# Slot rows staged during the attention, first stages reordered, and some weights rounded in memory in a recurrent block with routed rows

**Trace summary.** One profiled execution on the slowest core, in us unless ns is written; L12 is line 12 of the kernel. 1 busy time (PEld: TensorE's weight loads), 2 busy tenths in 40 slices (PEclk: granted clock), 3 DMA queues, 4 the chain that ended last, 5 costly groups with the idle time before them and its releaser, 6 DMA issues.

```text
span 2273.5 us, 34226 instructions; the slowest of 8 cores (2184.3 to 2273.5 us)
## 1 busy us (share of the span) xinstructions
PE 1788.8 (79%) x13931; PEld 1095.6 (48%) x13933; DVE 951.3 (42%) x1797; ACT 698.2 (31%) x1355; POOL 232.1 (10%) x373
## 2 busy tenths in 40 slices
PE   1567999999888888667999999999876566676623
PEld 0233444445555554236455545455555466666523
DVE  2546734446777544664223333333343520312223
ACT  1331000001222424554044544545664602021201
POOL 0000000000000110001000000000001011111364
PEclk9789999999999999899999999999989699999866
DMA  8554425226565358889031210300219399999951
GB/s 181 169 156 158 116 47 121 56 56 137 130 134 127 64 112 186 184 178 186 1 75 19 47 20 10 57 10 10 57 31 189 53 171 170 170 180 180 206 135 62
DMA packets 77209, 247.24 MB, mean 109 GB/s; under 512 B 10158, under 2 KB 18350, under 8 KB 73842
## 3 DMA queue, kind: packets, MB, share of 16 engines
q0 software_dynamic: 47520, 166.51, 41.4%
q1 hardware_dynamic: 29524, 78.44, 11.3%
HBM read 378.58 MB, written 22.02 MB: 176 GB/s over the span
## 4 chain that ended last, share of the span: by engine, by line
PE 29%; DMA 19%; DVE 6%; issue 5%; ACT 4%; POOL 1%; SPq 0%; DVEq 0%; ACTq 0%; POOLq 0%
DMA b_ring<-wu 13%; PE ps L1502 10%; PE ps L1498 9%; PE ps L1884 3%; DMA b_xp<-x_all 3%; DMA b_xr<-xs_rows 2%; PE ps L1554 1%; PE ps L874 1%; DVE b_fk L1697 1%; PE ps L1557 1%; PE ps L1577 1%; PE ps L1579 1%; ACT b_xn L1367 1%; DMA b_sv<-s_rows,b_si 1%; DVE b_ta L1841 1%
## 5 line engine op out<-in xcount | busy, mean ns | idle before, releaser
L592 PE MATMUL ps<-b_ring,b_xn 128*128 128x512 bf16 x1664 | 392.6, 397 | 5.3 <-DVE b_kl L659 5.3
L1972 POOL DMA_DIRECT2D b_ring<-wu x289 | 153.4, 538 | 1959.9 <-PE ps L592 498.1
L1654 ACT ACTIVATE b_pb<-ps 128x384 bf16<-128x384 f32 x464 | 219.8, 487 | 274.7 <-PE ps L1557 274.3
L874 PE MATMUL ps<-b_xn,b_ring 128*128 128x256 bf16 (+1 forms) x1536 | 266.8, 329 | 1.5 <-DVE b_v L674 1.5
L592 PEld LDWEIGHTS ps<-b_ring,b_xn 128*128 128x128 bf16 x1664 | 167.5, 102 | 208.0 <-issue 38.6
L1502 PE MATMUL ps<-b_ring,b_xn 128*128 128x512 bf16 x1024 | 249.8, 379 | 19.6 <-DVE b_vg L1723 13.3
L1498 PE MATMUL ps<-b_xn,b_ring 128*128 128x512 bf16 x1024 | 258.1, 379 | 6.2 <-DVE b_fk L1697 4.5
L1884 PE MATMUL ps<-b_h,b_ring 128*128 128x0 bf16 x2048 | 148.2, 232 | 92.8 <-issue 48.9
L1939 DVE TENSOR_TENSOR b_x<-ps,b_x 128x384 f32<-128x384 f32 x128 | 70.9, 557 | 340.1 <-PE ps L1884 285.5
L1884 PE MATMUL ps<-b_x2n,b_ring 128*128 128x0 bf16 x2048 | 144.0, 230 | 75.8 <-DMA b_ring<-wu 49.1
L874 PEld LDWEIGHTS ps<-b_xn,b_ring 128*128 128x128 bf16 x1536 | 150.2, 99 | 94.1 <-issue 2.7
(11 more groups left out here) (204 smaller groups left out, 2192.7 us busy)
## 6 DMA issues: line engine op xcount, KB each, us to landing
b_ring<-wu POOLq DMA_DIRECT2D x289, 512.0 KB
b_xb<-x_all SPq DMA_DIRECT2D x22, 1024.0 KB, 6.6
b_tab<-tabf SPq DMA_DIRECT2D x16, 768.0 KB, 5.8
b_tk<-tabk SPq DMA_DIRECT2D x40, 256.0 KB, 3.7
b_xp<-x_all SPq DMA_DIRECT2D x24, 256.0 KB, 7.5
out_own<-b_yo SPq DMA_DIRECT2D x24, 256.0 KB, 6.5
xn_rows<-b_xt SPq DMA_DIRECT2D x6, 512.0 KB, 4.0
xs_rows<-b_xs SPq DMA_DIRECT2D x4, 768.0 KB, 10.4
```

The lines of the kernel that those rows point to most:

```text
L592: i = pe.matmul(b.ps[n % 4][:], b.xn[:, ct, t * P:(t + 1) * P], w[:, (ct % 4) * 512:(ct % 4) * 512 + 512], start=(ct == 0), stop=(ct == CT ...
L874: i = pe.matmul(ps[:, 0:cw], wt[:, ct * P:(ct + 1) * P], b.xn[:, ct, r.L * P + c0:r.L * P + c0 + cw], start=(ct == 0), stop=(ct == CT - 1))
L1654: act.activation(b.pb[ti % 6][:, 0:cw], b.ps[2 + ti % 2][:, 0:cw], AF.Exp).then_inc(s["ex"], c.up("ex", ti))
L1972: pool.dma_start(out=b.ring[slot][:], in_=d["wu"][src]).then_inc(s[w], c.up(w, key, 16))
```

**Timings so far.**

| | us |
|---|---|
| time, median of three runs (lowest, highest) | 2294.86 (2272.9, 2440.36) |
| profiled execution, its own time | 2275.31 |
| span of core 3, six tiles, the slowest | 2273.5 |
| spans of the ten-tile cores 0, 2, 4, 6 | 2232.4, 2210.7, 2184.3, 2185.0 |
| spans of the six-tile cores 1, 3, 5, 7 | 2270.6, 2273.5, 2239.9, 2250.3 |
| core 3: TensorE busy, share of the span | 1788.8, 79% |
| core 3: weight loads on the chain that ended last | 12.8% |
| core 3: feed-forward begins (first matmuls on the chain) | 1799.6 |
| core 0: matmuls of the last second quarter, first to last start | 1994.6 to 2203.4 |

**Reference program.**

```python
xn = layernorm(x)
s  = retention(xn)            # qkv, rotary, decay mask, group norm, silu gate, projection
d  = argmax(xn @ w_router.T)
out0 = xn + simple_bias
out1 = xn + xn @ w_down.T @ w_up.T
out2 = transformer_layer(xn)  # ln1, causal attention over all rows, wo, ln2, gelu feed-forward
g  = silu(where(d == 0, out0, where(d == 1, out1, out2)))
return x + s * g
```

**Patch.** Six things change. Ahead of their use, GpSimd gathers the slot rows of x and s into a staging tile during the attention, and SyncE writes them to `x_slot` and `s_slot`; in the last quarter SyncE loads them from there in plain transfers, into one x buffer for each group of 512 columns, and the work on the slots is spread over the second units. On six-tile cores 80 feed-forward units are rounded in memory from `wu` to `wf` at points between earlier units, and loaded from `wf`. In S0 the x tiles are loaded ahead of constants, weights after the fourth unit and router rows; the statistics run one tile further ahead, and ten-tile cores have four normalized tiles, not two. In S3 the normalized rows are added on TensorE by a product with the identity, not loaded again and added on VectorE, and the scaling for the attention is put off, its last part into the query stage. In S5 the subtraction and product go two column tiles at a time.

```diff
+        self.rows = [(k, st) for st in range(self.OT) for k in ("x0", "s", "x1")]
+        u = self.umap[("FK", 2)]
+        for i, x in enumerate(self.rows):
+            ex.setdefault(u + i // 2, []).append(("row",) + x)
+        self.early = [U_F1 + u for u in range(128) if u % 8 < 5] if L else []
+        room = []
+        if L:
+            for p in range(1, 4):
+                room += [(("RKT", p, 3), 5), (("RV", p, 3), 3)]
+            room += [(("Q", h), 1) for h in range(0, H, 2)] + [(("G", ct), 1) for ct in range(0, CT, 2)]
+            room += [(("FK", h), 4) for h in (4, 5, 6, 8, 9, 10, 12, 13, 14, 15)]
...
+                ex.setdefault(self.umap[key] + 1, []).append(("cast", i))
...
+        GS = 4 * self.NR
+        self.back = {}
+        for g in range(3):
+            for j in range(1, GS):
+                a, e = (j - 1) * self.OT // (GS - 1), j * self.OT // (GS - 1)
+                i = (g + 1) * GS + j
+                self.back[(i // self.NR, i % self.NR)] = [(g, st) for st in range(a, e)]
...
         stats(0)
+        shift(0)
+        stats(1)
...
                 dve.wait_ge(s["tp"], c.at("tp", (t, 1)))
                 dve.tensor_copy(b.xn[:, 8:16, t * P:(t + 1) * P], ...
+                if t + 1 < r.TT:
+                    shift(t + 1)
+                if t + 2 < r.TT:
+                    stats(t + 2)
...
+                col = (r.L + t) * P
+                for j in range(4):
+                    i = pe.matmul(b.ps[3 + n % 2][:, j * P:(j + 1) * P], b.xn[:, p * 4 + j, col:col + P],
+                                  eye, start=False, stop=(j == 3), skip_group_check=True)
...
+    def norm_due(self, n):
+        r = self.r
+        each = 4 * len(r.all_ch)
+        p, t = divmod(n, r.OT)
+        if p == 0:
+            return CT * (t + 1) // r.OT
+        if p < 4:
+            return CT + (p - 1) * each + each * (t + 1) // r.OT
+        return CT + 3 * each + min(each, (n - 4 * r.OT + 2) // 2)
...
-            sp.dma_start(out=b.xnp[x][:], in_=d["xn_rows"][t * P:(t + 1) * P, p * 512:(p + 1) * 512]
-                         ).then_inc(s["xl%d" % x], c.up("xl%d" % x, ("n", n), 16))
...
+    def sp_s4(self, sp):
+        r, b, d, s, c = self.r, self.b, self.d, self.s, self.c
+        for i, (k, st) in enumerate(r.rows):
+            sp.wait_ge(s["gr" + k[0]], c.at("gr" + k[0], i))
+            if k == "s":
+                sp.dma_start(out=d["s_slot"][st * P:(st + 1) * P, :], in_=b.sts[:]
+                             ).then_inc(s["gws"], c.up("gws", i, 16))
+            else:
+                c0 = int(k[1]) * 1024
+                sp.dma_start(out=d["x_slot"][st * P:(st + 1) * P, c0:c0 + 1024], in_=b.stx[:]
+                             ).then_inc(s["gwx"], c.up("gwx", i, 16))
...
+    def sp_s7(self, sp):
...
+        sp.wait_ge(s["f1"], c.at("f1", (63, r.NR - 1)))
...
+        for g in range(4):
+            if g:
+                sp.wait_ge(s["sl7"], c.at("sl7", (g * 4 - 1, r.NR - 1)))
+            for k, (t0, nt, _, _) in enumerate(r.ranges):
...
+                sp.dma_start(out=b.xo[g][:, t0:t0 + nt, :], in_=xrow[:, t0:t0 + nt, g * 512:(g + 1) * 512]
+                             ).then_inc(s["lx%d" % k], c.up("lx%d" % k, g, 16))
+            for k, (t0, nt, _, _) in enumerate(r.ranges):
+                if g:
+                    sp.wait_ge(s["yb"], c.at("yb", (g - 1) * r.OT + t0 + nt - 1))
+                sp.dma_start(out=b.sv[:, t0:t0 + nt, :], in_=srow[:, t0:t0 + nt, g * 512:(g + 1) * 512]
+                             ).then_inc(s["ls%d" % k], c.up("ls%d" % k, g, 16))
...
-            if u == r.umap[("F2", 3, 10)]:
-                self.pool_fetch(pool, 0)
+            if u == 4:
+
+                pool.wait_ge(s["xn"], c.at("xn", 4))
...
+            if src in r.early:
+                if src == r.early[0]:
+                    pool.wait_ge(s["cast"], c.at("cast", len(r.early) - 1))
+                pool.dma_start(out=b.ring[slot][:], in_=d["wf"][r.early.index(src)]
+                               ).then_inc(s[w], c.up(w, key, 16))
+            else:
+                pool.dma_start(out=b.ring[slot][:], in_=d["wu"][src]).then_inc(s[w], c.up(w, key, 16))
...
         for g in range(4):
             self.pool_store(pool, g)
-            if g < 3:
-                self.pool_fetch(pool, g + 1)
...
+        if x[0] == "cast":
+            pool.dma_start(out=d["wf"][x[1]], in_=d["wu"][r.early[x[1]]]
+                           ).then_inc(s["cast"], c.up("cast", x[1], 16))
+            return
...
+    def pool_row(self, pool, k, st):
+        r, b, d, s, c = self.r, self.b, self.d, self.s, self.c
+        i = r.rows.index((k, st))
+        same = [j for j in range(i) if r.rows[j][0][0] == k[0]]
+        if same:
+            pool.wait_ge(s["gw" + k[0]], c.at("gw" + k[0], same[-1]))
+        else:
+            self.rows_landed(pool)
+            pool.wait_ge(s["an"], c.at("an", len(self.norm_steps()) - 1))
+            pool.wait_ge(s["qe"], c.at("qe", H * r.NR - 1))
...
+            pool.indirect_dma_start(
+                out=b.stx[:], out_offset=None,
+                in_=d["x_all"][0:r.TK, :].rearrange("t (k n) -> (t k) n", n=1024),
+                in_offset=bass.IndirectOffsetOnAxis(ap=b.xi[:, int(k[1]), st:st + 1], axis=0)
+            ).then_inc(s["grx"], c.up("grx", i, 16))
```

More of the change, by code:

```diff
@@ L409, in __init__ @@
         xt = m.top
-        self.xt = [m.new(f"xt{i}", [P, C], BF16) for i in range(2)]
+        self.xt = [m.new(f"xt{i}", [P, C], BF16) for i in range(r.NX)]
         end = m.top
@@ L484, in __init__ @@
         self.pb = [m.new(f"pb{i}", [P, W], BF16) for i in range(6)]
+        top4 = m.top
         m.top = z3d
         self.q2 = [m.new(f"q2{i}", [P, W], BF16) for i in range(2)]
+        if L:
+            m.top = max(m.top, top4)
+            self.sts = m.new("sts", [P, C], BF16)
         m.top = x0
@@ L498, in __init__ @@
         self.xq = [m.new(f"xq{i}", [P, W], BF16) for i in range(3)]
+        ztb = m.top
+        self.ta = [m.new(f"ta{i}", [P, 2, W], F32) for i in range(2)]
         self.ms = m.new("ms", [P, OWN], F32)
         self.rv = m.new("rv", [P, OWN], F32)
-        self.ta = [m.new(f"ta{i}", [P, W], F32) for i in range(2)]
-        self.tb = [m.new(f"tb{i}", [P, W], BF16) for i in range(2)]
+        m.top = z3 + 4 * OWN * 2
+        self.tb = [m.new(f"tb{i}", [P, 2, W], BF16) for i in range(2)]
+        assert m.top <= ztb
         m.top = z2
         self.sgb = m.new("sgb", [P, 4, OWN], BF16)
-        self.xo = [m.new(f"xo{i}", [P, 512], F32) for i in range(OT)]
-        self.sv = [m.new(f"sv{i}", [P, 512], BF16) for i in range(OT)]
+        self.xo = [m.new("xo0", [P, OT, 512], F32)]
+        self.sv = m.new("sv", [P, OT, 512], BF16)
         assert m.top <= z3
+        m.top = x0
+        self.xo += [m.new(f"xo{g}", [P, OT, 512], F32) for g in range(1, 4)]
         self.peak = m.peak
@@ L614, in act_s0 @@
             act.wait_ge(s["rs"], c.at("rs", t))
[L615 to L619, removed]
+            if t >= r.NX:
+                act.wait_ge(s["tp"], c.at("tp", (t - r.NX, 1)))
+                if t - r.NX >= r.L:
+                    row = "row%d" % (t % r.NX)
+                    act.wait_ge(s[row], c.at(row, t - r.NX))
+            act.activation(b.xt[t % r.NX][:], b.xb[t % 3][:], AF.Identity, bias=b.nm[:, t:t + 1],
                            scale=b.rs[:, t:t + 1]).then_inc(s["xn"], c.up("xn", t))
@@ L795, in sp_s0 @@
         rows = d["xn_rows"].rearrange("(t p) c -> t p c", p=P)
[L796 to L803, removed]
+        sp.dma_start(out=b.xb[0][:], in_=xa[0]).then_inc(s["x0"], c.up("x0", 0, 16))
+        sp.dma_start(out=b.cf[:], in_=d["cf"]).then_inc(s["cst"], c.up("cst", 0, 16))
+        sp.dma_start(out=b.cb[:], in_=d["cb"]).then_inc(s["cst"], c.up("cst", 1, 16))
         nk = 0
@@ L813, in left_table @@
                          ).then_inc(s["tk%d" % (k % 3)], c.up("tk%d" % (k % 3), k, 16))
-        if r.L:
-            while nk < 3:
+        for t in range(1, 3):
+            sp.dma_start(out=b.xb[t][:], in_=xa[t]).then_inc(s["x%d" % t], c.up("x%d" % t, t, 16))
+            if r.L:
                 left_table(nk)
                 nk += 1
+        if r.L:
+            left_table(nk)
+            nk += 1
         for t in range(r.TT):
             sp.wait_ge(s["xn"], c.at("xn", t))
+            if t == 5:
+                for j in range(2):
+                    sp.dma_start(out=b.wr[:, j, :], in_=d["wr"][j + 1:j + 2, :].partition_broadcast(P)
+                                 ).then_inc(s["wr"], c.up("wr", j, 16))
             if t >= r.L:
-                sp.dma_start(out=rows[t - r.L], in_=b.xt[t % 2][:]
-                             ).then_inc(s["row%d" % (t % 2)], c.up("row%d" % (t % 2), t, 16))
+                row = "row%d" % (t % r.NX)
+                sp.dma_start(out=rows[t - r.L], in_=b.xt[t % r.NX][:]
+                             ).then_inc(s[row], c.up(row, t, 16))
             if t + 3 < r.TT:
@@ L834, in sp_s0 @@
```

(107 more changed lines are left out.)

100 lines of the change are left out of this document (46 added, 54 removed).

**Forecast.** Weight-unit loads were taken to bound slowest core 3's feed-forward, and GpSimd's queue the last quarter. Core 3: 2275 less 60 (units), 90 (tail) and 45 (first stages) gives 2080 us, between 2030 and 2160.

**Outcome.** The kernel now needs 6.9% less time.

The changed kernel took 2127.51 us in the median of four runs (2121.1 to 2186.93). The ratio to the kernel before is 0.9306, with a 95% interval of 0.9192 to 0.942; it leaves disturbed runs out, so that it compares 2121.1 to 2129.18 us with 2272.9 and 2294.86 us.

The account below looks back on a forecast made before the run.

Parts of the forecast that it names:

- The sum of the ten-tile core: Whole kernel on a ten-tile core: 2232 us less 153 for the tail and 40 for earlier stages, ending near 2040 us.
- A unit takes 2.4 us with TensorE setting the pace: Core 3's feed-forward before the last quarter: loads no longer the limit, 112 units shrink from 328 to about 265 us.
- The tail falls to 85 us on a ten-tile core: Last quarter of the second feed-forward matmul: 80 fetches leave GpSimd's queue, 238 to about 85 us; core 3 gains 90.
- The first stages return 45 us (40 on a ten-tile core): First stage and projection: earlier statistics, x ahead of weights and dropped row loads return about a third of TensorE's waits.
- 240 us in the worst: Earlier stages: 80 rounding transfers of 3 us, all on the path, would cost 240 us and give 2320 us.
- The main rival: Earlier stages: roundings and staged rows delay the weight ring, so the kernel ends slower, at 2320 us; chance of slower 0.02.

**Why the prediction was right in direction and too high in gain.**

**The main cause.** The kernel is faster by 6.9% because two separate limits went, one on each kind of core, and neither alone gives the whole. On ten-tile cores 80 gathers through GpSimd's queue left the last quarter, which fell from 237.8 to 131.1 us on core 0. On six-tile cores 80 of 128 feed-forward units are read at half the bytes, so that the 64 first and 48 second units ahead of the last quarter took 265.1 us on core 3 and not 357. Rounding alone in the kernel before brought 0.9% (2261.07 us), since the ten-tile cores kept their tail; everything but the rounding brought 4.6% (2179.27 us), since the six-tile cores kept their loads. That it was the gathers that had held the last quarter is read from the trace, where they had taken 100.4 us of GpSimd's time with the gaps before them; no run put them back alone, nor the old order of the work on the slots or of the first stages.

**Direction and range: right.** 2080 us was forecast with 2030 to 2160, and 2127.51 us measured. Of the forecast gain of 9.4% the ratio shows 6.9%.

**The sum of the ten-tile core: the part that failed.** The forecast had six-tile core 3 as the slowest at 2080 us, and a ten-tile core at 2232 - 153 - 40 = 2040. Core 0 was the slowest at 2126.9 us, 87 us above its sum. Both terms were too large: the tail gave 107 us and not 153, and the 40 us of the earlier stages were gone when the last quarter began (1995.8 us, 1994.6 before). Core 3 ended at 2104.9 us, 25 us above its sum, and that it came so near is in part luck: its reads gave 32 us more than forecast, its tail 26 less and its earlier stages 33 less.

**A unit takes 2.4 us with TensorE setting the pace: right in the pace, wrong in the reason.** A unit took 2.37 us in the mean (265.1 us over 112 units), but 2.19 us once the stage was under way (1459 matmuls of 32 a unit in 100 us), so the agreement is luck. In that stretch TensorE was busy for 89.16 us of 100, and transfers still set the pace: the DMA share was 1.02, memory was read at 329 GB/s where it was 336 before, and the chain that ended last on that core runs through the loads, 14 to 16 us to land, with one unit's matmuls of 2.1 us between them. The gain was called 60 us and was 92 on core 3, because the feed-forward before was counted from the first long matmul piece of the chain at 1799.6 us; its first matmul started at 1764.8.

**The tail falls to 85 us on a ten-tile core: right in direction, mis-sized by 46 us.** It fell to 131.1 us. The forecast let the 40 stores begin 25 us into the quarter, and take 50 us, which leaves 10 to the end; they began at 50.8 us, took 68.5, and 11.8 followed. It had taken the plain loads of the staged rows for free. The first load of s took 33.5 us beside weight loads at a full DMA share, and TensorE stood still behind it. With the product, the s loads and the x loads left out in turn the last quarter took 129.3, 116.2 and 106.1 us: the loads are 23 us of the miss and the product 2. The other 21 us are for the most part stores that do not follow one another: with no loads they began at 29.0 us but still took 65.8, as they paused for VectorE's results. What slows the work ahead of them stays open. On core 3 the tail fell by 64 us where 90 were forecast.

**The first stages return 45 us (40 on a ten-tile core): earned on core 0, then given back.** Core 0 was 49 us ahead when the value matmuls of the attention began, a little more than forecast, and 2.5 us ahead when they ended. The prediction named the danger, rows and roundings delaying the weight ring, but gave it no price in the likeliest case. The DMA share was 0.45 to 0.61 there; what was scarce was GpSimd's place in the queue. A gather of x waits until SyncE has written the row before it out of the staging tile, so four value loads whose slots came free at once went out over 44 us, and TensorE waited 42.9 us. With the same gathers moved to the key loads alone, those loads went out in 2.15 us, the feed-forward of core 0 began at 1551.5 us and not 1591.6, and the kernel took 2091.14 us. That is 36 us of the 47.5 by which the forecast was missed. Core 0 then ended at 2086.1 us, and the 46 us still above its sum are those of the tail. The roundings on the other cores made the delay longer: without them, and with the gathers where they were, the longest wait was 29.5 us and the feed-forward of core 0 began at 1570.4 us.

**The roundings were not free.** The sum gave them no price in the likeliest case and 240 us in the worst. Without them the feed-forward of core 3 began 45 us earlier, and 21 us of that were lost while tiles of x still loaded: five roundings went out at 117.7 us, and a tile of x then landed after 18.9 us and not 10.4, in the median. So core 3 got only 12 us from the earlier stages where 45 were forecast. In the kernel before, with the old order of those stages, the same roundings delayed its feed-forward by 17 us.

**The main rival did not come about**: the time did not end on the slower side, since what the ring and the roundings took (46 us on core 0, 45 us on core 3) was less than what the tail and the smaller reads gave.

**What to carry to other kernels.**

A transfer moved to a stage with idle DMA engines can still cost much time if it waits in the queue that also issues that stage's weights: look for the place where several loads become due at once, and put nothing that waits between them. Where cores do different work, price a change on each kind of core and take the slowest at the end; a change that helps one kind brings only as much as the other allows. Rounding weights in memory pays where the reads of a later stage are at their limit, but its reads and writes have to be charged to the stage in which they run, on the core that rounds and on its neighbours.

**What the runs showed of the hardware.**

Six-tile cores read at nearly one rate, 336 and 329 GB/s, whether the units were 32-bit or mostly bf16 in memory, and a unit, which fills the same 0.52 MB of the ring either way, took 3.1 us in the one and 2.19 in the other. So here the bytes read, not those written to the ring, went with the pace of the loads.

TensorE's idle time put down to "issue" in the last quarter, ahead of the feed-forward matmuls, went with the indirect transfers of GpSimd. Before, core 0 had 120 of them; the view of TensorE's waits there gives (total us, times, longest us):

```profile
PE ps L1884 <- issue: 57.6, 64, 2.5
```

After, with the 40 stores that are left, the same view from 1995 us on gives:

```profile
PE ps L1972 <- issue: 4.4, 10, 1.1
```

That the one causes the other was not tried.

Rounding on the six-tile cores made the ten-tile cores 10 to 23 us later when nothing else was changed, by the medians of runs made side by side.
